# A four-layer sequence kernel on one core: first weight chunk taken in halves, last unit squared one step earlier

## The edit

- Chunk 0 of the mask, of the weight and of x is loaded in halves of 512 columns (the second half of x after chunk 2's weight). The block sums, the spread, the comparison, the high and low parts and the product of the first tile with chunk 0 go by halves; the first half's mask multiply is on VectorE instead of GpSimd.
- TensorE issues 4 unread matmuls ahead of the first spread, 8 behind it, and 5 and 3 around the spread of chunk 2. The product of tile 1 with chunk 0 comes after that spread.
- On VectorE the identity of chunk 1 is added before x's low part of tile 1, and the low part of chunk 2's weight is taken before the comparison of chunk 3.
- Behind the last turn, ScalarE squares the last unit (square1(LAST_END - 1)) before normalise_c(TPB - 1) instead of after it, and VectorE takes the last unit's variance after the sums of tile TPB - 2 and one scale1 instead of before them.
- Some semaphores are merged: bias1 and bias3, the window weight with the small inputs, expert_a with the LoRA inputs, wout with bout, and the two bias products. Their waits count on.

The diff, without the merged semaphores:

```diff
@@ -557,13 +562,20 @@
                 for i, t in enumerate(zf_place(m)):
                     sp.dma_start(zf_dram[i][:, tokens(m)], t.bitcast(F32)).then_inc(zf_stored[m % 2], 16)
 
-            for k in range(KC):
+            sp.dma_start(mask_in[:, 0, FIRST_HALF], a["mask_t"][0][:, FIRST_HALF]).then_inc(mask_half, 16)
+            sp.dma_start(mask_in[:, 0, LAST_HALF], a["mask_t"][0][:, LAST_HALF]).then_inc(mask_loaded[0], 16)
+            sp.dma_start(w0_in[:, 0, FIRST_HALF], a["w0_t"][0][:, FIRST_HALF]).then_inc(w0_half, 16)
+            sp.dma_start(x_first[:, 0, FIRST_HALF], a["x_t"][0][:, FIRST_HALF]).then_inc(first_half, 16)
+            sp.dma_start(w0_in[:, 0, LAST_HALF], a["w0_t"][0][:, LAST_HALF]).then_inc(w0_loaded[0], 16)
+            for k in range(1, KC):
                 load_w0(k)
+                if k == 2:
+                    sp.dma_start(x_first[:, 0, LAST_HALF], a["x_t"][0][:, LAST_HALF]).then_inc(first_loaded[0], 16)
                 if k < FIRST:
                     sp.dma_start(x_first[:, k], a["x_t"][k]).then_inc(first_loaded[k], 16)
             load_x(FIRST)
             load_x(FIRST + 1)
...
@@ -666,15 +678,40 @@
 
         @block.tensor
         def _(pe):
+            def spread_half_blocks():
+                pe.wait_ge(summed, 1)
+                pe.matmul(ps[:, 6, 0:NB // 2], same_block[:], block_sum[:, 0, 0:NB // 2], start=True, stop=True)\
+                  .then_inc(spread, 1)
+                pe.wait_ge(summed, 2)
+                pe.matmul(ps[:, 7, NB // 2:NB], same_block[:], block_sum[:, 0, NB // 2:NB], start=True, stop=True)\
+                  .then_inc(spread, 1)
+
+            def first_half_product(half):
+                pe.wait_ge(w0_hi_ready, half + 1)
+                pe.wait_ge(w0_lo_ready, half + 1)
+                if half == 0:
+                    pe.wait_ge(hi_ready, 1)
+                    pe.wait_ge(lo_ready, 1)
+                terms(0, half, 0, wall_x)
+
+            def keep_first_busy(count):
+
+                for _ in range(count):
+                    pe.matmul(ps[:, 5, 0:P], same_block[:], same_block[:], start=True, stop=True)
+
             def spread_blocks(k):
-                pe.wait_ge(summed, k + 1)
-                at_least(pe, on_ready, k - 1)
+                pe.wait_ge(summed, k + 2)
+
+                pe.wait_ge(on_ready, max(k - 1, 1))
                 pe.matmul(ps[:, 6 + k % 2, 0:NB], same_block[:], block_sum[:, k], start=True, stop=True)\
                   .then_inc(spread, 1)
 
             def first_product(k, t):
-                pe.wait_ge(w0_hi_ready, k + 1)
-                pe.wait_ge(w0_lo_ready, k + 1)
+                pe.wait_ge(w0_hi_ready, k + 2)
+                pe.wait_ge(w0_lo_ready, k + 2)
+                if t == 0 and k == KC // 2:
+                    pe.wait_ge(hi_half, 1)
+                    pe.wait_ge(lo_half, 1)
                 if k == 0:
                     pe.wait_ge(hi_ready, t + 1)
                     pe.wait_ge(lo_ready, t + 1)
...
@@ -948,14 +985,19 @@
 
 
             pe.wait_ge(consts, 3 + P // 32)
-            spread_blocks(0)
+            keep_first_busy(4)
+            spread_half_blocks()
+            keep_first_busy(8)
+            first_half_product(0)
             spread_blocks(1)
-            first_product(0, 0)
+            first_half_product(1)
+            keep_first_busy(5)
+            spread_blocks(2)
+            keep_first_busy(3)
             first_product(0, 1)
-            spread_blocks(2)
             first_product(1, 0)
+            spread_blocks(3)
             first_product(1, 1)
-            spread_blocks(3)
             first_product(0, 2)
             first_product(1, 2)
             spread_blocks(4)
...
@@ -1279,7 +1321,16 @@
                 act.activation(chance[:], logits[:], ACT.Exp).then_inc(exp_done, 1)
 
 
-            for k in range(KC):
+            act.wait_ge(first_half, 16)
+            act.activation(flat(x_hi[:, 0, 0:KC // 2]), x_first[:, 0, FIRST_HALF], ACT.Identity).then_inc(hi_ready, 1)
+            act.wait_ge(diag_ready, 1)
+            act.activation(wall_x[:, 0, 0, FIRST_HALF], w0_in[:, 0, FIRST_HALF], ACT.Identity).then_inc(w0_hi_ready, 1)
+            act.wait_ge(masked, 1)
+            act.activation(wall_x[:, 0, 0, LAST_HALF], w0_in[:, 0, LAST_HALF], ACT.Identity).then_inc(w0_hi_ready, 1)
+            for k in range(1, KC):
+                if k == 2:
+                    act.wait_ge(first_loaded[0], 16)
+                    act.activation(flat(x_hi[:, 0, KC // 2:]), x_first[:, 0, LAST_HALF], ACT.Identity).then_inc(hi_half, 1)
                 if k < FIRST:
                     split_x(k)
                 w0_hi(k)
@@ -1367,8 +1418,8 @@
                     act.activation(wout_hi[:], wout[:], ACT.Identity).then_inc(wout_hi_ready, 1)
             square1(LAST_END - 2)
             normalise_c(TPB - 2)
+            square1(LAST_END - 1)
             normalise_c(TPB - 1)
-            square1(LAST_END - 1)
             silu_x(LAST_END - 3)
             split_x(B_END)
             silu_x(LAST_END - 2)
@@ -1428,8 +1479,17 @@
                 dve.tensor_reduce(block_sum[:, k], mask_in[:, k].rearrange("p (n c) -> p n c", n=NB), AX, ALU.add)\
                    .then_inc(summed, 1)
 
+            w0_first = w0_in[:, 0, FIRST_HALF].rearrange("p (n c) -> p n c", n=NB // 2)
+
+            def first_sums(half):
+                blocks = slice(half * NB // 2, (half + 1) * NB // 2)
+                dve.wait_ge((mask_half, mask_loaded[0])[half], 16)
+                dve.tensor_reduce(block_sum[:, 0, blocks],
+                                  mask_in[:, 0, (FIRST_HALF, LAST_HALF)[half]].rearrange("p (n c) -> p n c", n=NB // 2),
+                                  AX, ALU.add).then_inc(summed, 1)
+
             def compare(k):
-                dve.wait_ge(spread, k + 1)
+                dve.wait_ge(spread, k + 2)
                 dve.tensor_scalar(block_on[:, k], ps[:, 6 + k % 2, 0:NB], 0.0, None, ALU.is_gt).then_inc(on_ready, 1)
 
             def add_identity(k):
@@ -1439,7 +1499,7 @@
                 dve.tensor_tensor(diag, diag, ident[:], ALU.add).then_inc(diag_ready, 1)
 
             def w0_low(k):
-                dve.wait_ge(w0_hi_ready, k + 1)
+                dve.wait_ge(w0_hi_ready, k + 2)
                 dve.tensor_tensor(wall_x[:, k, 1], w0_in[:, k], wall_x[:, k, 0].bitcast(F32), ALU.subtract)\
                    .then_inc(w0_lo_ready, 1)
...
@@ -1863,25 +1923,45 @@
 
             dve.memset(mean_col[:], 1.0 / P).then_inc(consts, 1)
             dve.memset(one[:], 1.0)
-            block_sums(0)
-            compare(0)
-            add_identity(0)
+            first_sums(0)
+            first_sums(1)
+            dve.wait_ge(spread, 1)
+            after(dve.tensor_scalar(block_on[:, 0, 0:NB // 2], ps[:, 6, 0:NB // 2], 0.0, None, ALU.is_gt))
+            dve.wait_ge(w0_half, 16)
+            after(dve.tensor_tensor(w0_first, w0_first,
+                                    block_on[:, 0, 0:NB // 2].unsqueeze(2).broadcast_to([P, NB // 2, 32]), ALU.mult))
+            dve.wait_ge(ident_ready, 1)
+            dve.tensor_tensor(w0_in[:, 0, 0:P], w0_in[:, 0, 0:P], ident[:], ALU.add).then_inc(diag_ready, 1)
+            dve.wait_ge(spread, 2)
+            dve.tensor_scalar(block_on[:, 0, NB // 2:NB], ps[:, 7, NB // 2:NB], 0.0, None, ALU.is_gt).then_inc(on_ready, 1)
+            dve.wait_ge(hi_ready, 1)
+            dve.tensor_tensor(flat(x_lo[:, 0, 0:KC // 2]), x_first[:, 0, FIRST_HALF],
+                              flat(x_hi[:, 0, 0:KC // 2]).bitcast(F32), ALU.subtract).then_inc(lo_ready, 1)
+            dve.wait_ge(w0_hi_ready, 1)
+            dve.tensor_tensor(wall_x[:, 0, 1, FIRST_HALF], w0_in[:, 0, FIRST_HALF], wall_x[:, 0, 0, FIRST_HALF].bitcast(F32),
+                              ALU.subtract).then_inc(w0_lo_ready, 1)
             block_sums(1)
-            split_x(0)
+            dve.wait_ge(w0_hi_ready, 2)
+            dve.tensor_tensor(wall_x[:, 0, 1, LAST_HALF], w0_in[:, 0, LAST_HALF], wall_x[:, 0, 0, LAST_HALF].bitcast(F32),
+                              ALU.subtract).then_inc(w0_lo_ready, 1)
             compare(1)
-            w0_low(0)
-            split_x(1)
             block_sums(2)
             add_identity(1)
+            split_x(1)
             compare(2)
             w0_low(1)
             block_sums(3)
+            add_identity(2)
+            dve.wait_ge(hi_half, 1)
+            dve.tensor_tensor(flat(x_lo[:, 0, KC // 2:]), x_first[:, 0, LAST_HALF],
+                              flat(x_hi[:, 0, KC // 2:]).bitcast(F32), ALU.subtract).then_inc(lo_half, 1)
             split_x(2)
-            add_identity(2)
+            w0_low(2)
             compare(3)
             block_sums(4)
             for k in range(2, KC):
-                w0_low(k)
+                if k > 2:
+                    w0_low(k)
                 if k + 1 < KC:
                     add_identity(k + 1)
                 if k + 2 < KC:
@@ -2001,10 +2081,10 @@
```

(55 more changed lines are left out.)

## What the kernel has to compute

```python
x = L0_attn_data
x = _layernorm(x + _L0_attn_ref(x, weight, mask))        # dense layer, weight masked in 32x32 blocks
x = _layernorm(x + _L0_ffn_ref(x, ...))                  # dense layer with a LoRA adapter for each batch
x = _layernorm(x + _L1_attn_ref(x, ...))                 # 1024 -> 128, four layers of norm, recurrence, MLP, -> 1024
x = _layernorm(x + _L1_ffn_ref(x, ...))                  # dense layer with routed LoRA experts
```

```python
block_mask = mask.reshape(nb, BLOCK_H, kb, BLOCK_W).astype(jnp.float32).sum(axis=(1, 3)) > 0
elem_mask = jnp.repeat(jnp.repeat(block_mask, BLOCK_H, axis=0), BLOCK_W, axis=1)
out = jnp.einsum('bsk,nk->bsn', data, weight * elem_mask)
```

## Where the time went without the edit

| what | value |
|---|---|
| time, median of 3 | 1697.48 us (1696.23 to 1697.96) |
| profiled execution, its own time | 1696.03 us |
| its span in the trace | 1694.2 us |
| TensorE (PE) busy | 1650.8 us, 97% |
| VectorE (DVE) busy | 1050.7 us, 62% |
| ScalarE (ACT) busy | 648.2 us, 38% |
| GpSimd (POOL) busy | 434.7 us, 26% |
| chain that ended last, by engine | PE 89%, DVE 4%, issue 3%, ACT 2%, DMA 1%, POOL 1% |

### Profiler output for the unedited kernel

How to read it: one execution, slowest core, us unless ns; L and a number is a source line. 1 busy time by engine, 2 the same in 40 slices (tenths; PEclk the granted TensorE clock), 3 DMA queues, 4 the chain that set the end, 5 groups by cost and what they waited for, 6 DMA issues and landing times.

```text
span 1694.2 us, 22876 instructions
## 1 busy us (share of the span) xinstructions
PE 1650.8 (97%) x8068; PEld 1335.9 (79%) x8068; DVE 1050.7 (62%) x1999; ACT 648.2 (38%) x937; POOL 434.7 (26%) x371
## 2 busy tenths in 40 slices
PE   6999999999999999999989999999899999999998
PEld 5788888888888888888876667666678788888886
DVE  6433454435555555566777877777867776776633
ACT  2434333433333333322344555545533333433311
POOL 4111111100000000000267777773223221221200
PEclk9999999999999999999999999999999999999999
DMA  7324233333333333332140000001455465555421
GB/s 274 112 100 142 96 124 125 125 112 112 115 105 113 115 113 115 115 138 84 47 175 26 1 1 1 1 1 70 180 190 208 160 210 202 193 187 186 131 87 50
DMA packets 72690, 196.59 MB, mean 116 GB/s; under 512 B 8834, under 2 KB 17026, under 8 KB 72322
## 3 DMA queue, kind: packets, MB, share of 16 engines
q1 hardware_dynamic: 51842, 125.92, 22.5%
q10 hardware_dynamic: 20736, 69.22, 10.2%
HBM read 122.75 MB, written 72.35 MB: 115 GB/s over the span
## 4 chain that ended last, share of the span: by engine, by line
PE 89%; DVE 4%; issue 3%; ACT 2%; DMA 1%; POOL 1%; ACTq 0%; SPq 0%; DVEq 0%; POOLq 0%
PE ps L689 20%; PE ps L691 20%; PE ps L690 20%; PE ps L896 6%; PE ps L838 3%; PE ps L703 3%; PE ps L796 2%; PE ps L844 2%; PE ps L888 2%; PE ps L886 2%; PE ps L887 2%; PE ps L864 1%; PE ps L745 1%; PE ps L810 1%; PE ps L809 1%
## 5 line engine op out<-in xcount | busy, mean ns | idle before, releaser
L689 PE MATMUL ps<-wall_x,x_hi 128*128 128x512 f32 x1008 | 399.9, 397 | 8.8 <-DVE wall_x L1443 3.8
L691 PE MATMUL ps<-wall_x,x_lo 128*128 128x512 f32 x1008 | 394.1, 391 | 0.0
L690 PE MATMUL ps<-wall_x,x_hi 128*128 128x512 f32 x1008 | 394.0, 391 | 0.0
L2098 POOL TENSOR_TENSOR rstd<-var_eps,minus_half 128x1 f32<-128x1 f32 x96 | 77.2, 804 | 886.5 <-DVE minus_mean L1478 886.5
L1469 DVE BATCH_NORM_STATS2 stats<-row 128x6 f32<-128x512 f32 x192 | 133.0, 694 | 174.6 <-ACT row L1127 170.2
L689 PEld LDWEIGHTS ps<-wall_x,x_hi 128*128 128x128 f32 x1008 | 190.2, 189 | 51.0 <-issue 8.1
L691 PEld LDWEIGHTS ps<-wall_x,x_lo 128*128 128x128 f32 x1008 | 190.2, 189 | 40.5
L690 PEld LDWEIGHTS ps<-wall_x,x_hi 128*128 128x128 f32 x1008 | 190.4, 189 | 37.8
L689 PE MATMUL ps<-wall_y,x_hi 128*128 128x512 f32 x512 | 202.4, 395 | 0.0
L691 PE MATMUL ps<-wall_y,x_lo 128*128 128x512 f32 x512 | 199.6, 390 | 0.0
L690 PE MATMUL ps<-wall_y,x_hi 128*128 128x512 f32 x512 | 199.4, 389 | 0.0
(11 more groups left out here) (262 smaller groups left out, 2813.0 us busy)
## 6 DMA issues: line engine op xcount, KB each, us to landing
x_scratch<-row ACTq DMA_DIRECT2D x64, 512.0 KB, 2.8
x_in<-x_scratch SPq DMA_DIRECT2D x64, 512.0 KB, 4.0
w_first<-in_w_t SPq DMA_DIRECT2D x64, 256.0 KB, 3.1
out<-row ACTq DMA_DIRECT2D x32, 512.0 KB, 2.9
x_in<-in_x_t SPq DMA_DIRECT2D x29, 512.0 KB, 3.4
cx<-x_scratch SPq DMA_DIRECT2D x24, 512.0 KB, 4.1
x_scratch<-cx ACTq DMA_DIRECT2D x24, 512.0 KB, 3.3
w_in<-in_w_t SPq DMA_DIRECT2D x32, 256.0 KB, 3.1
```

The lines of the kernel that those rows point to most:

```text
L689: pe.matmul(bank, hi[:, k], wall[:, k, 0, cols], start=(k == 0), stop=False)
L690: pe.matmul(bank, hi[:, k], wall[:, k, 1, cols], start=False, stop=False)
L691: return pe.matmul(bank, lo[:, k], wall[:, k, 0, cols], start=False, stop=(k == KC - 1))
L2098: pool.tensor_tensor(rstd[:, i:i + 1], var_eps[:, i:i + 1], minus_half[:, 0:1], ALU.pow)\
```

## Expected

TensorE (97% busy) was taken as the limit outside two short stretches where it waits for other engines. 1697.5 - 2.7 (start) - 2.1 (last unit) = 1692.7 us, range 1689.8 to 1696.0.

## Timing with the edit

| kernel | median us | runs | lowest to highest |
|---|---|---|---|
| before | 1697.09 | 18 | 1695.92 to 1699.11 |
| changed | 1693.45 | 18 | 1690.19 to 1694.90 |

The forecast was 1692.7 us, range 1689.8 to 1696.0.

A forecast was written before the change was run, and what follows sets the result against it.

The forecast's parts named there:

- The last unit: Behind the last turn: squared one normalisation sooner, the chain through the router to the weight product moves up about 2.1 us.
- should arrive at the end: Both stretches where TensorE waits: elsewhere TensorE has work queued (97% busy), so time won in either should reach the end.
- The start: Chunks 0 to 2: chunk 1's identity and chunk 2's low part come sooner on VectorE; gain 2.7 us.
- the comparison of chunk 1: At the start: estimated about 0.3 us sooner, with an uncontended mask multiply, putting the identity at about 14.2.
- The low part of chunk 1: At the start on VectorE: ready at about 17.0 us instead of 19.8.
- the first product on chunk 2: At the start on TensorE: starts at about 23.7 us instead of 26.42; after that TensorE is the limit.
- The new order on VectorE: At the start: identity of chunk 1 ahead of x's low parts, chunk 2's low part ahead of chunk 3's comparison; 2.7 us.
- The unread products only hold the clock and should fit in waits: TensorE's unread matmuls at the start: they keep the clock up, fit in waits, and have no term in the sum.
- The other side: Late half transfers or chunk 1's comparison 3 us late: start loses 4 us, last unit gains 2, 1699.5 us; slower 0.06.

## Looking back

### Why the prediction was right, and which of its steps missed

**The main cause.** The gain is the sum of two parts that work apart. With the new start alone (halves of chunk 0, new orders, unread products, merged semaphores) the time was 0.9986 (0.9977 to 0.9995) of that before, with the last unit's move alone 0.9987 (0.9979 to 0.9996), and with both 0.9977 (0.9971 to 0.9983): about 2.4, 2.2 and 3.9 us less. The forecast was 2.7, 2.1 and 4.8.

**The last unit, 2.1 us: right in mechanism and size.** The step said that TensorE waits 2.94 us for the last square, and that squaring one normalisation sooner moves the chain through the router up by 2.1 us. With this part alone the wait was 0.90 us, and the way from the turn ahead to the first weight product fell from 28.93 to 26.83 us. In the changed kernel it fell to 27.44, since 16 unread records ahead of the router's turn ran at half clock, which is 1.2 instead of 2.4 GHz granted (3.58 instead of 2.05 us). Behind it the changed kernel gave 0.9 us back. A weight load landed late, and this wait of TensorE, 0.20 us before, grew:

```profile
1230.67 0.69 DVE L1562 TENSOR_TENSOR w_more<-ps,w_more 128x512 f32<-128x512 f32 x1 [2.17 <-DMA w_more<-in_w_t]
...
1232.06 0.47 PE L726 MATMUL ps<-wall_x,x_hi 128*128 128x512 f32 x1 [1.37 <-ACT wall_x L1236]
```

The same wait in the kernel before:

```profile
1235.62 0.47 PE L689 MATMUL ps<-wall_x,x_hi 128*128 128x512 f32 x1 [0.20 <-ACT wall_x L1194]
```

That what is won in either stretch "should arrive at the end" was therefore a little too simple: about 1 us of the sum of 4.8 was not to be had in that trace. With the last unit's move alone the distance to the kernel before was the same at the end as at the weight product, so this loss does not come with the move as such.

**The start, 2.7 us: near in size, with wrong steps inside.** The start alone gave 2.4 us (0.8 to 3.9). That this is near 2.7 is in part luck, since the steps that lead to it missed. The forecast put the comparison of chunk 1 0.3 us sooner than 11.83 us; it came at 11.9 to 13.2 in the seven traces with the halved start, since VectorE's list has the half steps of chunk 0 ahead of it. The low part of chunk 1 was forecast for 17.0 and ended at 18.42, and the first product on chunk 2 came at 25.43 and not at 23.7. VectorE had the low part of chunk 2 ready at 23.46, sooner than that: it was TensorE's list that set the start, since it held tile 1's product behind unread ones until 17.70 and then ran on with one gap of 0.55 us. In the pair compared first the lead was only 1.0 us. Over two traces each of the same instructions, 26.42 and 27.94 before, 25.43 and 24.15 changed, the mean is 2.4 us. The new order on VectorE, which the forecast took for the source of the lead, shows no clear gain by itself: with it alone the ratio was 0.9994 (0.9985 to 1.0003) and the product came at 27.06, because VectorE then stood 2.86 us for a spread that TensorE had behind tile 1's product.

**"The unread products only hold the clock and should fit in waits": the step that failed.** It had no term in the sum, and it decides whether there is a gain. Without the 20 products the changed kernel took 1699.0 us (ratio 1.0003, 0.9994 to 1.0012), and the halved start without them and without the last unit's move 1701.2 us (1.0017, 1.0009 to 1.0026), 6.3 us more by the medians than with them (5.3 by the ratios). Yet the first product on chunk 2 started at 25.39 us without them and at 25.43 with them: the chain of chunks doesn't need them. What makes the difference lies behind the chain:

- Their number in TensorE's instruction list. Without them a 16 KB instruction load fell into the store of the first finished tile (57.08 to 58.03 us; last packets at 58.72 and not 56.97), so ScalarE got the row buffer 1.9 us later, and the fourth tile's first product came 1.9 us later; TensorE stood 2.89 us and then ran 3.4 us at half clock. That made 3.3 us of the 5.2 us between the two traces, and 3.2 us in the pair without the last unit's move. Cut to one column, the 20 products keep the list and do almost no work: the instruction load came at 55.17, the fourth tile was in time, and the kernel took 1695.3 us (0.9986, 0.9977 to 0.9995). That is 0.17% of the 0.26% between without and with, by the timed runs; the traced execution of the narrow ones was their slowest (1698.1 us) and lost its time elsewhere, 2.0 us by the first product on chunk 2 and the rest in later stretches at half clock. The Trainium skill, "Runtime: NRT & Kernel Launch", section "Instruction fetch mechanics", states that instructions are refilled in 16 KiB blocks over a DMA queue while the engine executes, at a cost that is mostly hidden. The block's size agrees with the one packet seen here. The cost was hidden at this place in the traces of nine of the eleven kernels, and not in the two in which the block came between packets of a store that is waited for.
- The clock. What the narrow ones lack is the work: full clock at 23.2 instead of 17.2 us. The remaining 0.09% (0.9986 against 0.9977) would be its share, but those two intervals overlap, so it is likely and not shown. The mean granted clock of the timed runs points the same way: 0.9930 changed, 0.9924 narrow, 0.9913 without the 20.

The same products in the kernel before showed no gain (1.0004, 0.9995 to 1.0013). There the load ran at 58.32 us, just behind the store's last packet (58.20), and with the products at 54.59, ahead of the store: it hit the store in neither.

**The other side** was seen in late half transfers or a late comparison of chunk 1, at 1699.5 us. The second came in part (up to 1.35 us late) and was absorbed. The real danger was one that the forecast didn't name: the same start without its 20 unread products is slower than the kernel before (1.0017, 1.0009 to 1.0026).

**What stays open.** The changed kernel's trace has 10.2 us at half clock in the middle of the span and the trace of before 17.1. The extra 3.4 us at 764.5, behind 3.63 us of one-column matmuls, make 1.5 us of that pair's difference. In some traces the clock falls there and in some not, with the same instructions around it, so one trace of each kernel can't tell how much of the 3.9 us is such falls. The mean granted clock of the timed executions bounds it: 0.9925 over 77 of the kernel before (those timed beside the experiments) and 0.9930 over 18 of the changed one, the start not counted. By an estimate from these (the share of the clock that was lost times the span) that is 12.7 and 11.8 us lost, so falls account for about 0.9 us of the 3.9 at most, with some 0.6 us of scatter. Open too is which piece of the new start is needed. The order on VectorE alone and the unread products alone show no gain, and halves with the new orders but without unread products lose; whether the new orders on both engines with the unread products would do as well with chunk 0 whole was not run, and neither were the merged semaphores alone.

### What to carry to other kernels

Size a change of a microsecond or two by parts run alone and by timed ratios; the start of this kernel moved by 1.3 to 1.5 us between traces of the same instructions, more than most of the terms. Before an in-order list is reordered on one engine, look for the wait that the other engine's order puts in its place: with VectorE's new order alone, VectorE stood 2.86 us for a spread that TensorE held behind its product. And count instructions as well as work: here 20 matmuls fewer ahead of a tight store moved an instruction load into it.

### What the hardware showed that was not expected

**A 16 KB instruction load delays a store.** It took 0.95 us on one DMA engine; the store's last packets came 1.75 us later than without it, and the row buffer 1.9 us later.

**Which of two engines starts first was worth 1.5 us.** The product on chunk 2 moved from 26.42 to 27.94 us between two traces with the same start. Timeline of the kernel before, and then of the one with the last unit's move alone:

```profile
18.45 1.23 DVE L1443 TENSOR_TENSOR wall_x<-w_in,wall_x 128x1024 fp32r<-128x1024 f32 x1
18.61 2.85 POOL L2091 TENSOR_TENSOR w_in<-w_in,block_on 128x1024 f32<-128x1024 f32 x1 [2.43 <-DVE block_on L1433]
```

```profile
18.21 1.91 POOL L2091 TENSOR_TENSOR w_in<-w_in,block_on 128x1024 f32<-128x1024 f32 x1 [2.11 <-DMA w_in<-in_w_t]
...
18.38 2.82 DVE L1443 TENSOR_TENSOR wall_x<-w_in,wall_x 128x1024 fp32r<-128x1024 f32 x1 [0.25 <-ACT wall_x L1106]
```

VectorE's row takes the low part of chunk 1, GpSimd's multiplies chunk 2 by its mask. With VectorE ahead by 0.16 us its subtraction takes 1.23 us and GpSimd's multiply 2.85; with GpSimd ahead by 0.17 us it is 2.82 and 1.91. The order of two starts less than 0.2 us apart was worth 1.5 us, since the subtraction was what TensorE waited for. In the traces of the other nine kernels VectorE was ahead, by 0.16 or 0.17 us. The Trainium skill, "SBUF — State Buffer", section "SBUF: two separate sides", states that VectorE with two inputs in SBUF and GpSimd take turns on a shared port pair, and that whoever starts first has it for its whole instruction. By that rule these traces agree.
